# Routed stage gathers rows of sum, shift and scale into eight buffers; last tile but one routed inside the last aggregation; tile table by partition

### What is the reference?

```
xn = layernorm(x)
x = x + gnn(xn, edges) + attention(xn)       # r is all but the second aggregation
# second aggregation of gnn: z = dinv * (A @ z2) + r,  A: 3125 x 3125 counts
f = layernorm(x)                             # no gamma, no beta
logits = f @ router_w.T                      # 768 -> 8
e_sel = max(top_i of the top 2)
x = x + silu(f @ w1[e_sel]) @ w2[e_sel]      # 768 -> 128 -> 768
```

### What does the change do?

The last aggregation no longer stores the sum to `out` and the normalised row, split in two f16 parts, to `hl_dram`. It stores one f32 row of ZW = 770 numbers to `z_rows`: the sum z, a shift (minus mean times scale) and a scale. For routing, the normalised tile is transposed in f32 by six transposes (`turn32`), where it was twelve f16 ones (`turn`); ScalarE evicts the high part, and VectorE then takes the low part as the difference. The routed stage gathers rows of `z_rows` into NG = 8 buffers (they were 6); ScalarE normalises them (`rows_normal`, one activation with scale and bias from the row), TensorE transposes them in f32, and the result on VectorE is the product plus the gathered z, which is scattered to `out` without adding. The down product uses one pair of PSUM banks for all tiles, and the transposes two. The routing of tile T - 2 moves from behind the last aggregation's last tile into it. The table has one tile per partition (columns of one element) instead of 32 columns on all partitions, and its constant parts are made ahead of the last aggregation. The zeroing of the gather buffers stands ahead of the last tile's `slots` store.

```diff
 FAR_ROW = 1 << 24
 R, S2 = N - (T - 1) * P, 64
 LO_ACT = 3
-NG, NO = 6, 4
+NG, NO = 8, 4
+ZW = D + 2
...
         key_dram = dram("key_dram", [UNITS, EPU * P])
         xn_dram = dram("xn_dram", [NP, D])
         y_dram = dram("y_dram", [NP, D])
-        hl_dram = dram("hl_dram", [NP, 2 * D], F16)
+        z_rows = dram("z_rows", [NP, ZW])
         slots = dram("slots", [SLOTS, 1], I32)
...
         a2 = [at(RT + NP * u, 2, NP, dt=F16) for u in range(2)]
         FW = RT + 2 * NP
         rl = [at(RW + D * u, D) for u in range(2)]
-        z_out = [at(RW + 2 * D + D * u, D) for u in range(2)]
+        z_out = [at(RW + 2 * D + ZW * u, ZW) for u in range(2)]
         w_in = lambda k: at(FW + 1032 * k, 2 * (HB + NX), dt=F16)
         w_out = lambda e: at(FW + 6192 + D * e, 2 * D, dt=F16)
 
-        fn = at(RW + 4 * D, D)
-        fhl = [at(RW + 5 * D + D * u, 2 * D, dt=F16) for u in range(2)]
+        fn = [at(RW + 2 * D + 2 * ZW + D * u, D) for u in range(2)]
         rT = [at(RW + 7 * D + HD * part, D, dt=F16) for part in range(2)]
         rw_raw = at(RT + 18944, K, NX)
         rw = at(RT + 18992, K, 2 * NX, dt=F16)
         nmax = at(RT + 19100, 2)
         lnb = at(RT + 19104, 2, 16)
 
-        g_in = [at(RX + D * u, 2 * D, dt=F16) for u in range(NG)]
-        g_in32 = [at(RX + D * u, D) for u in range(NG)]
-        FR = RX + NG * D
+        g_in = [at(RX + ZW * u, ZW) for u in range(NG)]
+        FR = RX + NG * ZW
         fT = [[at(FR + HD * (2 * part + u), D, dt=F16) for u in range(2)] for part in range(2)]
         hact = [at(FR + 1536 + P * u, P) for u in range(2)]
         act_hi = [at(FR + 1792 + P // 2 * u, P, dt=F16) for u in range(2)]
         act_lo = [at(FR + 1920 + P // 2 * u, P, dt=F16) for u in range(2)]
         fo = [at(FR + 2048 + D * u, D) for u in range(NO)]
-        reach, reach_n = at(FR + 2048 + NO * D, FT, NX), at(FR + 2304 + NO * D, FT, NX)
+        ident32 = at(WST, P)
+        gx = [at(FR + 2560 + NO * D + D * u, D) for u in range(2)]
         TAB = WST + 2304
         ids = at(TAB, FT, dt=I32)
         ntile, ends, ntile_i = at(TAB + 32, NX), at(TAB + 40, NX), at(TAB + 48, NX, dt=I32)
+        ones8, reach, reach_n = at(TAB + 192, NX), at(TAB + 200, NX), at(TAB + 208, NX)
+        row_no, expert_f, first_f, base_f = [at(TAB + 216 + 2 * k, 2) for k in range(4)]
+        expert_i, base_i = [at(TAB + 224 + 2 * k, 2, dt=I32) for k in range(2)]
 
 
         pair = [ctx.enter_context(nc.psum_tensor(f"pair{i}", [P, 2, 512], F32)) for i in range(4)]
         bank = lambda b: pair[b // 2][:, b % 2, :]
         bank16 = lambda b: pair[b // 2][:, b % 2, :].bitcast(F16)
         wide = lambda i: pair[i][:, :, 0:HD]
+        turned = lambda i: pair[i][:, :, :].rearrange("p a b -> p (a b)")[:, 0:D]
+        FREE = D - 512
         halves = lambda ap: ap.rearrange("p (a b) -> p a b", a=2)
 
...
+        f_alo, f_alo_base, f_y, f_y_base = k_cast, UNITS, kp_full, UNITS * TC
+        f_out, added = sem("f_out"), [sem("added0"), sem("added1"), far_st, scattered[0]]
         added_base = [0] * 2 + [16, 16 * G * groups[0]]
...
             sp.wait_ge(table, 1)
             sp.wait_ge(slot_st, slot_base + 16 * T)
             for j in range(FT):
-                base = sp.value_load(base_i[0:1, j:j + 1], min_val=0, max_val=SLOTS - P)
+                base = sp.value_load(base_i[j:j + 1, 0:1], min_val=0, max_val=SLOTS - P)
                 if j >= 4:
                     sp.wait_ge(rows_ld[j % 4], 16 + 16 * (j // 4))
                 sp.dma_start(ids[:, j:j + 1], slots[bass.ds(base, P), :]).then_inc(rows_ld[j % 4], 16)
...
             for n in range(T):
+                if n == T - 1:
+                    pool.wait_ge(g2_full, T)
+                    for u in range(NG):
+                        made.link(nc.gpsimd.memset(g_in[u], 0.0))
                 pool.wait_ge(f_slot, n + 1)
                 nc.gpsimd.indirect_dma_start(
                     slots, bass.IndirectOffsetOnAxis(ap=slot[:, n:n + 1], axis=0),
                     tok[:, tile_at(n):tile_at(n) + 1], None,
                     bounds_check=SLOTS - 1, oob_is_err=False).then_inc(slot_st, 16)
 
-            pool.wait_ge(g2_full, T)
-            for u in range(NG):
-                made.link(nc.gpsimd.memset(g_in32[u], 0.0))
             for u, stores in ((0, 13), (1, 12)):
-                pool.wait_ge(xn_st[u], 32 * stores)
                 pool.wait_ge(out_st[u], 16 * stores)
 
             def gather_rows(j):
                 pool.wait_ge(rows_ld[j % 4], 16 + 16 * (j // 4 + 1))
                 if j >= NG:
-                    pool.wait_ge(g_tr, j - NG + 1)
+                    pool.wait_ge(f_out, j - NG + 1)
                 nc.gpsimd.indirect_dma_start(
-                    g_in[j % NG], None, hl_dram, bass.IndirectOffsetOnAxis(ap=ids[:, j:j + 1], axis=0),
+                    g_in[j % NG], None, z_rows, bass.IndirectOffsetOnAxis(ap=ids[:, j:j + 1], axis=0),
                     bounds_check=NP - 1, oob_is_err=False).then_inc(gathered[j % NG], 16)
 
             def add_rows(j):
                 pool.wait_ge(f_out, j + 1)
                 nc.gpsimd.indirect_dma_start(
                     out, bass.IndirectOffsetOnAxis(ap=ids[:, j:j + 1], axis=0), fo[j % NO], None,
-                    bounds_check=NP - 1, oob_is_err=False, compute_op=ALU.add).then_inc(added[j % NO], 16)
+                    bounds_check=NP - 1, oob_is_err=False).then_inc(added[j % NO], 16)
 
             for j in range(NG):
                 gather_rows(j)
 
             def route_evict(n):
                 act.wait_ge(tr_done, n + 1)
-                nc.scalar.copy(rT[0], bank16(4)[:, 0:D]).then_inc(ev_hi, 1)
+                nc.scalar.copy(rT[0], turned(2)).then_inc(ev_hi, 1)
 
             def layer2(n, u, i):
-                act.wait_ge(out_ev, n + 1)
-                act.dma_start(out[bass.ds(tile_at(n) * P, P), :], z_out[u]).then_inc(out_st[u], 16)
                 if reused(n):
                     route_evict(n - 1)
                 act.wait_ge(var_ready, C + n + 1)
                 nc.scalar.activation(lnb[:, u, 0:1], lnb[:, u, 1:2], ACT.Sqrt).then_inc(sd_ready, 1)
                 act.wait_ge(xn_ready, T + n + 1)
-                if reused(i):
-                    act.wait_ge(xn_st[u], 16 * (13 - u) + 16 * i)
-                    act.wait_ge(tr_done, n - 1)
-                nc.scalar.copy(fhl[u][:, 0:D], fn).then_inc(hi_ready, 1)
-                act.wait_ge(lo_ready, T + n + 1)
-                act.dma_start(hl_dram[bass.ds(tile_at(n) * P, P), :], fhl[u]).then_inc(xn_st[u], 16)
-
-            over_tiles(act, layer2)
+                act.dma_start(z_rows[bass.ds(tile_at(n) * P, P), :], z_out[u]).then_inc(out_st[u], 16)
+
+            over_tiles(act, layer2, T - 2)
+            layer2(T - 2, 1, T // 2 - 1)
+            layer2(T - 1, 0, T // 2)
             route_evict(T - 1)
+
+            def rows_normal(j):
+                q = j % NG
+                act.wait_ge(gathered[q], gathered_base[q] + 16 * (j // NG) + 16)
+                if j >= 2:
+                    act.wait_ge(g_tr, j - 1)
+                nc.scalar.activation(gx[j % 2], g_in[q][:, 0:D], ACT.Identity, bias=g_in[q][:, D:D + 1],
+                                     scale=g_in[q][:, D + 1:D + 2]).then_inc(f_norm, 1)
 
             def rows_evict(j):
                 act.wait_ge(g_tr, j + 1)
-                nc.scalar.copy(fT[0][j % 2], bank16(0)[:, 0:D]).then_inc(fT_hi, 1)
+                nc.scalar.copy(fT[0][j % 2], turned(j % 2)).then_inc(fT_hi, 1)
 
             def silu(j):
                 act.wait_ge(f_h, j + 1)
-                nc.scalar.activation(hact[j % 2], bank(2 + j % 2)[:, 0:P], ACT.Silu).then_inc(f_act, 1)
+                nc.scalar.activation(hact[j % 2], bank(4 + j % 2)[:, 0:P], ACT.Silu).then_inc(f_act, 1)
                 act.wait_ge(f_act, j + 1)
                 nc.scalar.copy(act_hi[j % 2], hact[j % 2]).then_inc(f_ahi, 1)
 
+            rows_normal(0)
+            rows_normal(1)
             rows_evict(0)
+            rows_normal(2)
             rows_evict(1)
             silu(0)
             for j in range(FT):
+                if j + 3 < FT:
+                    rows_normal(j + 3)
                 if j + 2 < FT:
                     rows_evict(j + 2)
                 if j + 1 < FT:
...
             evict_h(T - 1, 0)
             second_rows(T - 1, 0)
 
+            row8 = lambda ap: ap.rearrange("p (o e) -> p o e", o=1)
+            col8 = lambda ap: ap.rearrange("p (e o) -> p e o", o=1)
+            fixed = Chain(dve, dve_done, links(4))
+            fixed.link(nc.vector.tensor_copy(ident32, ident))
+            fixed.link(nc.vector.tensor_copy(row_no[:, 0:1], tok[:, 0:1]))
+            fixed.link(nc.vector.memset(ones8, 1.0))
+            fixed.link(nc.vector.tensor_tensor(upto, row8(iota8).to_broadcast([P, NX, NX]),
+                                               col8(iota8).to_broadcast([P, NX, NX]), ALU.is_le))
+
             def finish(n, u, i):
```

(152 more changed lines are left out.)

2 lines of the change are left out of this document (removed).

### What does the profiler show before the change?

How to read it: one execution, slowest core, us unless ns; L and a number is a source line. 1 busy time by engine, 2 the same in 40 slices (tenths; PEclk the granted TensorE clock), 3 DMA queues, 4 the chain that set the end, 5 groups by cost and what they waited for, 6 DMA issues and landing times.

```text
span 2435.7 us, 44796 instructions
## 1 busy us (share of the span) xinstructions
PE 2339.3 (96%) x16783; PEld 1584.5 (65%) x16783; DVE 1262.1 (52%) x2843; ACT 870.8 (36%) x1323; POOL 868.5 (36%) x615
## 2 busy tenths in 40 slices
PE   5999999999999999999999999999999999999697
PEld 3878787878666666665666666666665566666375
DVE  6757575735667676766214344344431444444444
ACT  3546464634737374553113222222220111111143
POOL 1001215567778777776630112111100000000166
PEclk9999999999999999999999999999999999999899
DMA  7778786654331313224336767767755465554287
GB/s 280 284 279 290 259 275 163 171 129 81 66 66 1 65 0 65 26 27 98 59 55 224 238 204 219 225 205 214 227 172 197 141 213 177 201 181 156 74 184 141
DMA packets 172421, 385.63 MB, mean 158 GB/s; under 512 B 74800, under 2 KB 81818, under 8 KB 166396
## 3 DMA queue, kind: packets, MB, share of 16 engines
q1 hardware_dynamic: 90220, 313.83, 37.2%
q0 software_dynamic: 71264, 40.45, 15.0%
q10 hardware_dynamic: 10800, 29.50, 3.1%
HBM read 222.76 MB, written 166.44 MB: 160 GB/s over the span
## 4 chain that ended last, share of the span: by engine, by line
PE 78%; DVE 7%; ACT 7%; issue 4%; POOL 1%; DMA 1%; SPq 1%; DVEq 0%; ACTq 0%; POOLq 0%
PE pair L1884 33%; PE pair L387 31%; PE pair L1702 5%; PE pair L1682 2%; DVE arena L1337 2%; DVE arena L1339 2%; DVE arena L1343 2%; ACT arena L941 2%; PE pair L1632 2%; PE pair L1691 1%; ACT arena L872 1%; POOL out_rows L795 1%; PE pair L1804 1%; ACT arena L951 1%; ACT arena L878 1%
## 5 line engine op out<-in xcount | busy, mean ns | idle before, releaser
L387 PE MATMUL pair<-arena 128*128 128x384 f16 (+2 forms) x5760 | 897.1, 317 | 5.3 <-issue 3.4
L741 POOL DMA_INDIRECT cells<-arena x392 | 660.5, 1685 | 563.9 <-DMA cells<-arena 430.0
L1884 PE MATMUL pair<-arena 128*128 128x384 f16 x4900 | 813.9, 326 | 0.9 <-DVE arena L1503 0.9
L387 PEld LDWEIGHTS pair<-arena 128*128 128x128 f16 x5760 | 563.7, 98 | 321.2 <-issue 7.7
L1884 PEld LDWEIGHTS pair<-arena 128*128 128x128 f16 x4900 | 474.0, 98 | 306.7 <-issue 2.1
L773 POOL DMA_INDIRECT slots<-arena x25 | 28.8, 1150 | 484.4 <-DVEq L1558 451.8
L1702 PE MATMUL pair<-arena 128*128 128x66 f32 x1200 | 157.8, 275 | 4.9 <-ACT arena L912 4.5
L1702 PEld LDWEIGHTS pair<-arena 128*128 128x128 f32 x1200 | 146.7, 192 | 13.7 <-ACT arena L912 11.4
L912 ACT ACTIVATE arena<-pair,arena 128x256 f32<-128x256 f32 x300 | 123.8, 473 | 67.4 <-PE pair L1682 64.9
L1012 ACT ACTIVATE arena<-arena 128x768 f32<-128x768 f32 x25 | 23.4, 935 | 334.5 <-DVE arena L1437 334.5
L759 POOL DMA_DIRECT2D arena<-cells x25 | 30.3, 1213 | 293.3 <-DMA arena<-cells 286.7
(11 more groups left out here) (202 smaller groups left out, 2451.5 us busy)
## 6 DMA issues: line engine op xcount, KB each, us to landing
cells<-arena SPq DMA_DIRECT2D x50, 800.0 KB, 9.6
ahl_dram<-arena SPq DMA_DIRECT2D x23, 1600.0 KB, 10.7
arena<-ahl_dram SPq DMA_DIRECT2D x23, 1600.0 KB, 7.7
arena<-in_x SPq DMA_DIRECT2D x70, 384.0 KB, 3.9
arena<-key_dram SPq DMA_DIRECT2D x28, 896.0 KB, 5.8
arena<-cells SPq DMA_DIRECT2D x25, 800.0 KB, 7.4
arena<-cells POOLq DMA_DIRECT2D x25, 800.0 KB, 7.7
split_w<-arena SPq DMA_DIRECT2D x32, 384.0 KB
```

The lines of the kernel that those rows point to most:

```text
L387: ins = nc.tensor.matmul(dst[half], left(k, a), right(k, b, half), start=start and n == 0, stop=stop and n == 2)
L741: nc.gpsimd.indirect_dma_start(cells[k], bass.IndirectOffsetOnAxis(ap=idx_all[:, m:m + 1], axis=0), val_all[:, m:m + 1], None, bounds_chec ...
L1884: ins = nc.tensor.matmul(pair[u][:, half, 0:HD], a[:, 0, s * P:(s + 1) * P], X[part][:, s, half * HD:(half + 1) * HD], start=(s == 0 and p ...
```

### What were the times without the change?

| | us |
|---|---|
| median of 3 runs | 2439.72 |
| lowest and highest | 2438.98, 2440.8 |
| the profiled execution's own time | 2437.48 |
| its span in the profile | 2435.7 |
| mean granted clock of TensorE | 0.989 |

### Faster or slower?

Run time stayed within half a per cent, down by 0.33%.

| | before | changed |
|---|---|---|
| median us | 2439.08 (2438.43 to 2440.8) | 2431.35 (2429.34 to 2432.45) |
| ratio, 95% interval | | 0.9967 [0.9954, 0.9979] |
| span of the profiled execution | 2435.7 | 2430.7 |
| last matmul of the last aggregation ends | 2286.7 | 2287.7 |
| from there to the end of the span | 149.0 | 143.0 |

What follows compares the result with a forecast made beforehand. GpSimd was taken to bound the routed stage. Net -1 to -2 us ahead of it, -11 us from its pace over 26 tiles and -2 us from earlier gathers sum to about -15 us: 2425 us, range 2412 to 2452.

Steps and rivals of the forecast that it cites:

- Direction and mechanism: Routed stage: a scatter that doesn't add lowers GpSimd's pace from 3.24 to 2.7 us; faster by over 0.2%: chance 0.68.
- The pace of the routed stage: Routed stage: GpSimd 2.7, TensorE 2.6 to 2.9, taken as 2.8 us per tile; -0.44 each over 26 tiles, -11 us.
- The two more buffers: Start of the routed stage: two more gathers ahead of the first scatter give -2 us.
- The tail of 6.9 us behind the last gather: End of the routed stage: the 6.9 us from the last gather to the first turn stay.
- Ahead of the routed stage: Last aggregation to first routed tile: earlier routing and no f16 split, less added costs, net -1 to -2 us.
- The table by partition: Behind the last aggregation: the table's shorter chain is hidden behind the 4.3 us slots store, so no gain.
- The other side, f32 transposes at the price of f32 products: Aggregation and routed stage: six transposes take 1.6 us, aggregation +22 us, TensorE 3.5 us per tile; 2455 us; slower: chance 0.25.

### Why the forecast gain of about 15 us was twice the measured one

**Direction and mechanism: right, but the scatter is not the only way to this gain.** The forecast was 15 us faster because a scatter that doesn't add would free GpSimd. The kernel got 7.7 us faster, because the routed stage now runs at TensorE's pace of 3.14 us per tile, where GpSimd's 3.24 us and waits for gathered rows had made it 3.31. The scatter that doesn't add is enough for most of that: made in the kernel before and nothing else, it took 6.2 us off (2433.55 us). But the other parts of the change are nearly enough too: the changed kernel with the adding scatter put back took 2433.28 us, 3.1 over the changed kernel and 5.1 under the kernel before, both measured beside it (2430.21 and 2438.40). In its trace the first turn comes 2.4 us earlier behind the aggregation, and from 2320 us on nothing waits for gathered rows, where TensorE's weight loads waited 11.2 us for them in the kernel before. The gains of 6.2 and 5.1 us don't add up, as both end at the same limit of TensorE: together they gave 8.2 us in that measurement.

An indirect scatter of 128 rows of 3 KB occupied GpSimd for 1586 ns with adding and 1016 ns without, while a gather took 1033 and 1018 ns. The first scatter of the kernel before, in a stretch with the DMA engines busy 0.17 of the time, was as long as the others (1.60 us), so a full DMA queue doesn't explain the length. The adding ones also kept the DMA engines busy 0.97 of the time, where it was 0.64 with that one edit in the kernel before, and gathers landed after 6.3 us where they landed after 4.1.

**The pace of the routed stage, forecast at 2.8 us per tile: wrong, and this is the step that cost the forecast its number.** It took GpSimd's 2.7 us rightly (2.66 where nothing else limits) and gave TensorE 2.6 to 2.9 us, without a row behind it. The stage ran at 3.14 us per tile, so the pace gave 5.3 us from the first turn to the last (102.6 to 97.3), where 11 were forecast. The trace of the kernel before had the right figure: for its last five turns the chain that ended last stays on TensorE, through turn, up and down product, and the turns stand 3.21, 3.25, 3.20 and 3.14 us apart. Part of this time is the weights' address, which 24 of a tile's 30 matmuls take from the expert's number, and which shows in no busy row: PE looks busy without a gap. With a constant expert in its place the tile took 2.65 us and the kernel 2415.8 us, 15.5 less, although the expert numbers were still read into registers.

So before the change two limits lay almost on each other, GpSimd at 3.24 us and TensorE at 3.1 to 3.2. Removing one gave only the distance between them and the waits. The constant expert alone in the kernel before left scatters at 3.24 us and gave 4.1 us; the scatter alone gave 6.2 us; both together, in the changed kernel, are 23 us under before. And with the constant expert in place, putting the adding back cost 13.2 us; without it, 3.1 us.

The Trainium skill, "Perfetto Trace Analysis", section "Sequencer Loop", says that the sequencer pushes engine instructions into a queue for the engine, and starts executing control instructions in its microcode. The 0.5 us per tile that the constant expert freed are in line with that, as the profile leaves register instructions out of busy time; no row shows them.

**The two more buffers, forecast at -2 us for two earlier gathers: needed for another reason.** In the changed kernel a buffer holds z until the result is added from it, so it is occupied longer. With six buffers the changed kernel took 2437.97 us, 6.6 more, and ScalarE waited 23.6 us for gathered rows. The two buffers pay for the late release; nearly the whole gain hangs on them. Whether earlier gathers gain anything by themselves no run shows alone. Where GpSimd still set the pace, in the changed kernel with the adding scatter, the stretch from the first scatter to the last turn was 1.4 and 2.5 us shorter than before (90.3 and 89.2 us, where it was 91.7), which agrees with the forecast.

**The tail of 6.9 us behind the last gather, forecast to stay: misread, and it went.** The 6.9 us are the landing of a gather issued at 2398.2 us, and four more gathers followed it, the last at 2412.1 us. In the changed kernel no engine waits for gathered rows from 2320 us on. Its last gather is issued at 2399.3 us, 12.6 us ahead of the last turn (5.9 before). What this is worth isn't known by itself, as TensorE sets the pace.

**Ahead of the routed stage, forecast at -1 to -2 us: right in sign, somewhat smaller.** The first turn comes 1.6 us earlier behind the aggregation's end, and the last tile of the aggregation takes 1.0 us more: 0.6 us net. The earlier start of the last tile's transposes (4.4 us) and the longer aggregation (1.0 us) were sized about rightly; 2.8 us of the gain went back before the first turn, where 2 were forecast: on the normalisation of the first gathered tile (1.03 us), on taking the low part of the router's operand after the high part (0.97 us), and on 0.6 us more between the slots store and the first gather. Routing the last tile but one inside the aggregation is worth 3.6 us by the times (2434.95 us with it put back behind) and 2.9 in the trace net of the longer aggregation; about 0.8 us of it is that the zeroing of the buffers then delays the last slots store.

**The end of the stage** is not in the forecast: from the last turn to the end of the span it is 18.8 us, where it was 17.8. The down product has one pair of PSUM banks, and that of the last tile waited 1.3 us for the result before it.

**The table by partition: no gain seen.** The forecast had it hidden behind the store of the slots, and the store (4.9 us, 4.3 before) is still what the list loads wait for in the chain. No run had it alone.

**The other side, f32 transposes at the price of f32 products: did not happen.** Six f32 transposes inside the aggregation took 0.65 us, about 0.11 us each, and twelve f16 ones 0.67 us, while an f32 product of 66 columns took 0.26 us. The Trainium skill, "TensorE: Matmul & The Clock Gate", section "Terms", says that the matmul of trn2 has a transpose mode that is four times faster for FP32, and the trace agrees in direction; that row speaks against this rival. The forecast's 2455 us for it also isn't the sum of its own terms: 2439.7 and 22 for the aggregation are already 2462, and with 3.5 us per tile in the routed stage (some 7 more over 26 tiles) and the 3 to 4 us gained elsewhere it comes to about 2465.

**What is left open.** In the changed kernel the adding scatter's cost is only known as 1 to 4.5 us (3.1 by the times of the two kernels measured side by side). The costs of the single PSUM pair for the down product and of the table weren't tried alone, nor were eight buffers in the kernel before. The traces place 5.0 us of the 7.7.

### What carries over to other kernels?

When an engine seems to set a stage's pace, work out the second slowest before forecasting a gain, from the observed spacing of its work in a stretch where it sets the pace; here the last tiles of the stage showed TensorE's 3.2 us before anything was changed. The gain of a change is the distance to that second limit, and two changes that each reach it don't add up. A TensorE stage with addresses from registers can pay for them even where its busy row has no gap, so compare its spacing with that of the same instructions at fixed addresses. When a buffer is to be read once more, later, the ring must grow with it, or the landing time of the loads comes onto the path.

### What did the runs show of the hardware?

- A GpSimd indirect scatter of 128 rows of 3 KB took 1.59 us with adding and 1.02 us without; a gather took 1.02 to 1.04. With one gather between them and nothing to wait for, two scatters stood 3.24 us and 2.66 us apart.
- The adding scatters occupied the DMA engines more at nearly the same rate: 0.97 of their time at 202 GB/s, against 0.64 at 207 GB/s in the same kernel with scatters that don't add.
- Addresses taken from a register in 24 of a tile's 30 matmuls cost 0.5 us per tile (3.14 us less 2.65), about 20 ns per such matmul or 30 ns per different address (16 of them) as estimates from these two; reading a number into a register each tile cost nothing on the path.
- An f32 transpose of 128 x 128 took 0.11 us at the granted clock of 1.00 (2.4 GHz); at the granted 0.50 (1.2 GHz) of the first tiles, after 20 us (2290 to 2310) in which TensorE was busy for 2.4 us, six took 1.56 us.
